# Values six slots behind with eight buffers, first norms and pair weights made in the expert block, output bias awaited at its first use

**Trace summary.** One profiled execution on the slowest core, in us unless ns is written; L12 is line 12 of the kernel. 1 busy time (PEld: TensorE's weight loads), 2 busy tenths in 40 slices (PEclk: granted clock), 3 DMA queues, 4 the chain that ended last, 5 costly groups with the idle time before them and its releaser, 6 DMA issues.

```text
span 1281.8 us, 31138 instructions
## 1 busy us (share of the span) xinstructions
PE 1173.2 (92%) x11813; PEld 760.7 (59%) x11820; DVE 803.8 (63%) x2017; ACT 674.6 (53%) x1375; POOL 818.2 (64%) x1098
## 2 busy tenths in 40 slices
PE   4899688998885979999999999999999999999997
PEld 2344455568562646665766665666666576666665
DVE  3777347723556558668658757757866865865552
ACT  2533142335412436656656656665665665666665
POOL 1778200040503577887887888878878788788886
PEclk9999679998987989999999999999999999999998
DMA  8200200022101421030130112103103013012101
GB/s 332 84 1 1 74 1 1 1 66 74 43 1 43 97 71 24 21 84 10 43 76 18 43 44 51 43 19 75 40 6 84 11 43 77 17 43 50 29 2 34
DMA packets 74752, 60.09 MB, mean 47 GB/s; under 512 B 38950, under 2 KB 69162, under 8 KB 73516
## 3 DMA queue, kind: packets, MB, share of 16 engines
q1 hardware_dynamic: 73580, 56.02, 17.0%
q0 software_dynamic: 1024, 2.09, 0.6%
HBM read 19.70 MB, written 4.72 MB: 19 GB/s over the span
## 4 chain that ended last, share of the span: by engine, by line
PE 58%; POOL 4%; ACT 3%; DVE 2%; issue 1%; DMA 1%; SPq 1%; DVEq 0%; POOLq 0%
PE S L1711 8%; PE S L1712 8%; PE S L1713 8%; PE A L1701 8%; PE O L1725 5%; PE O L1723 5%; PE O L1726 5%; PE M L1692 2%; POOL plow L1446 2%; PE M L1669 2%; PE M L1671 2%; PE M L1670 2%; PE M L1684 1%; ACT prob L1921 1%; ACT otok L1935 1%
## 5 line engine op out<-in xcount | busy, mean ns | idle before, releaser
L1446 POOL TENSOR_TENSOR plow<-prob 128x512 f16<-128x512 f32 (+3 forms) x640 | 582.6, 923 | 132.1 <-ACT prob L1921 110.3
L1921 ACT ACTIVATE prob<-S,keep_sigma 128x512 f32<-128x512 f32 (+3 forms) x640 | 383.2, 625 | 295.4 <-PE S L1713 295.3
L2021 DVE CUSTOM_DVE_ANT_0 junk<-A,mask_rows,part 128x512 bf16<-128x512 f32 (+3 forms) x384 | 249.9, 651 | 122.5 <-PE A L1701 86.5
L1723 PE MATMUL O<-V,prob 128*128 128x65 f16 x2176 | 234.1, 193 | 8.0 <-POOL plow L1446 8.0
L1725 PE MATMUL O<-V,prob 128*128 128x64 f16 x2176 | 233.8, 195 | 0.0
L1726 PE MATMUL O<-V,plow 128*128 128x65 f16 x2176 | 232.9, 192 | 0.0
L1711 PE MATMUL S<-rows 97*128 97x512 f16 (+3 forms) x640 | 223.4, 349 | 3.0 <-ACT prob L1921 2.4
L1723 PEld LDWEIGHTS O<-V,prob 128*128 128x128 bf16 x2176 | 203.5, 97 | 34.7 <-issue 6.4
L1712 PE MATMUL S<-rows 96*128 96x512 f16 (+3 forms) x640 | 222.8, 348 | 0.0
L1713 PE MATMUL S<-rows 96*128 96x512 f16 (+3 forms) x640 | 218.5, 346 | 0.0
L1725 PEld LDWEIGHTS O<-V,prob 128*128 128x128 bf16 x2176 | 202.6, 97 | 19.8 <-issue 0.3
(11 more groups left out here) (342 smaller groups left out, 1866.5 us busy)
## 6 DMA issues: line engine op xcount, KB each, us to landing
rows<-stage_rows SPq DMA_DIRECT2D x64, 256.0 KB, 3.3
V<-stage_v SPq DMA_DIRECT2D x16, 516.0 KB, 4.5
W<-in_W SPq DMA_DIRECT2D x2, 2048.0 KB
shifted<-turned SPq DMA_DIRECT2D x32, 128.0 KB, 2.2
rows<-stage_pos SPq DMA_DIRECT2D x64, 64.0 KB, 2.9
w<-in_w SPq DMA_DIRECT2D x2, 1024.0 KB
xe_rows<-zero SPq DMA_DIRECT2D x1, 1280.0 KB, 9.3
ye_rows<-xe SPq DMA_DIRECT2D x5, 256.0 KB, 3.0
```

The lines of the kernel that those rows point to most:

```text
L1446: pool.tensor_tensor(plow[:, k % PB, 0:w], full, full.bitcast(BF16).rearrange("p (q e) -> p q e", e=2)[:, :, 1], ALU.subtract).then_inc(s_ ...
L1723: pe.matmul(both, high[:, cs, 1], vh[h][:, j, 0:HS + 1], start=(j == 0 and s == 0), stop=False, skip_group_check=True)
L1921: act.activation(prob[:, k % PB, 0:w], S[k % 2][:, 0:w], ACT.Exp, scale=sigma[:, 2 * p + h:2 * p + h + 1]).then_inc(s_exp, 1)
L2021: dve.tensor_tensor_reduce(junk[:, g % 2, 0:w], A[g % 2][:, 0:w], add, -1.0, before, ALU.add, ALU.min, out).then_inc(s_max, 1)
```

**Old kernel.**

| what | us |
|---|---|
| time, median of 3 runs (1287.46 to 1288.64) | 1287.62 |
| the profiled execution: its own time, its span | 1283.69, 1281.8 |
| busy in the span: PE, POOL, DVE, ACT | 1173.2, 818.2, 803.8, 674.6 |
| PE busy in 370 to 387 us (expert block's end) | 8.84 of 17 |
| PE busy in 387 to 418 us (attention block's start) | 3.06 + 8.12 + 5.93 of 31 |
| PE busy in 418 to 446 us (first row scores, feed-forward) | 18.00 + 8.72 of 28 |
| PE busy in 446 to 457 us (first slots) | 3.71 of 11 |
| PE busy in 470 to 572 us (about one pair of heads) | 100.60 of 102 |
| first projection matmul (391.39 us), idle for the pair weights | 1.08 |

**Computes.**

```python
x = L0_attn_x                                    # (1, 2048, 128)
xn = _layernorm(x, axis=-1)
s = _L0_attn_ref(xn, ...)                        # ends in 4 dense experts, gated
g = _silu(_L0_ffn_ref(xn, ...))                  # 16 routed experts, capacity 160
x = x + s * g
xn = _layernorm(x, axis=-1)
s = _L1_attn_ref(xn, ...)
g = _silu(_L1_ffn_ref(xn, ...))
return x + s * g

def _L1_attn_ref(input, qkv, q_bias, positional, out_kernel, out_bias):
    w = qkv * (3.0 * x * h * n) ** (-0.25)
    q, k, v = jnp.einsum('bsx,xAnh->Abnsh', input, w)
    q = q + q_bias[:, None, :]
    a = jnp.einsum('bnqh,bnkh->bnqk', q, k) * h ** (-0.5)
    emb = jnp.einsum('sf,fnh->nsh', sins, positional * FREQS ** (-0.5))
    pos_scores = jnp.einsum('bnqh,nvh->bnqv', q, emb) * h ** (-0.5)
    a = a + relative_causal(pos_scores)
    a = jax.nn.softmax(jnp.where(mask, a, NEG_INF), axis=-1)
    o = jnp.einsum('bnqk,bnkh->bqnh', a, v).reshape(b, s, n * h)
    return o @ (out_kernel * (fan_in * fan_out) ** (-0.25)) + out_bias

def _L1_ffn_ref(x, W_r, W_k, W_v, mu_r, mu_k):   # x_prev is x shifted by one token
    r = sigmoid((mu_r * x + (1 - mu_r) * x_prev) @ W_r.T)
    k = (mu_k * x + (1 - mu_k) * x_prev) @ W_k.T
    return r * (square(relu(k)) @ W_v.T)
```

**Modification.** The values run six slots behind the scores (four before), with eight buffers of `prob` and `plow` (six). The last slots of each pair's plan that hang on DRAIN move with it: the projections of the next pair begin at slot 8 (6 before), while the position joins keep slot 11. In the expert block VectorE takes the third chunk's sum, statistics and the first norms, and then the scales, before it adds expert group 14 (before: group 15, scales first). GpSimd scales and splits the first pair's weights there, and the `mu` complement is made there; in `attention1` those three are gone. VectorE waits for the output bias ahead of the first projection sum instead of ahead of the slot loop. `ffw` is loaded first. To make room, `stats`, `mv` and small scale tiles share other tiles' memory, and `mu` and `pair_w` are kept across the blocks.

```diff
 SLOTS = 2 * NB
-PB = 6
-DRAIN = 4
+PB = 8
+DRAIN = 6
 SCALE = DRAIN + 3
...
             sp.dma_start(keep["angle"][:], dram["angle"]).then_inc(s_angle, 16)
+            sp.dma_start(keep["mu"][:, 0, :], dram["mu"]).then_inc(s_mu, 16)
             sp.wait_ge(s_zero, 1)
...
                                         bounds_check=SLOT_ROWS - 1, oob_is_err=False).then_inc(s_ga, 16)
+
+            first = slice(0, P)
+            pool.wait_ge(s_by, 1)
+            for by, w in ((by_qc, wq), (by_k, wk)):
+                v = w[:, first].rearrange("p (h d) -> p h d", d=HS)
+                pool.tensor_tensor(v, v, by[:, 0:2].unsqueeze(2).to_broadcast([P, 2, HS]), ALU.mult)
+            for s in range(2):
+                v = wpos[:, first].rearrange("p (s h f) -> p s h f", s=2, h=2)[:, s]
+                ins = pool.tensor_tensor(v, v, by_pos[:, 0:2].unsqueeze(2).to_broadcast([P, 2, FREQS]), ALU.mult)
+            ins.then_inc(s_w0, 1)
+            pool.wait_ge(s_w0, 1)
+            pool.wait_ge(s_rn, 1)
+            for k, w in enumerate((wq, wk, wpos, wv)):
+                ins = pool.tensor_copy(pair_w[:, k, 0, :], w[:, first])
+            ins.then_inc(s_w0h, 1)
+            pool.wait_ge(s_w0h, 1)
+            for k, w in enumerate((wq, wk, wpos, wv)):
+                ins = pool.tensor_tensor(pair_w[:, k, 1, :], w[:, first], pair_w[:, k, 0, :], ALU.subtract)
+            ins.then_inc(s_w0l, 1)
+            pool.wait_ge(s_w0l, 1)
 
...
                 dve.tensor_scalar(by_k, by_k, C_QKV * K_TOP, None, ALU.mult)
-                step(dve.tensor_scalar(by_qc, by_q[:], C_QKV, None, ALU.mult))
+                dve.tensor_scalar(by_qc, by_q[:], C_QKV, None, ALU.mult).then_inc(s_by, 1)
+                dve.wait_ge(s_by, 1)
                 for h in range(2):
...
                     dve.tensor_scalar(top2[:], top2[:], 1e-30, None, ALU.max).then_inc(s_hr1, 1)
-                elif n == ROUTED_AT + 5:
-                    scales()
                     x1(2)
...
                     early_norms1()
+                    scales()
                 add(n)
...
             x1(NC - 1)
+            dve.wait_ge(s_mu, 16)
+            step(dve.tensor_scalar(keep["mu"][:, 1, :], keep["mu"][:, 0, :], -1.0, 1.0, ALU.mult, ALU.add))
 
...
 
+            sp.dma_start(ffw[:], dram["ffw"]).then_inc(s_ffw, 16)
             for h in (0, 1):
...
                 sp.dma_start(rows[h][RH:KR, KHI, :], dram["unit_row"]).then_inc(s_table, 16)
-            sp.dma_start(ffw[:], dram["ffw"]).then_inc(s_ffw, 16)
-            sp.dma_start(mu[:], dram["mu"]).then_inc(s_ffw, 16)
             sp.dma_start(mask_rows[:], dram["mask_rows"]).then_inc(s_mask, 16)
...
         def _(pool):
-            def weights(p, p_next, first):
-
-                if not first:
-
-                    pool.wait_ge(s_item, base_n + PER * p)
+            def weights(p, p_next):
+
+                pool.wait_ge(s_item, base_n + PER * p)
                 at = slice(p_next * P, (p_next + 1) * P)
...
                 ins.then_inc(s_wh, 1)
-                pool.wait_ge(s_wh, p_next + 1)
+                pool.wait_ge(s_wh, p_next)
                 for k, w in enumerate((wq, wk, wpos, wv)):
...
 
-                pool.wait_ge(s_ffw, 32)
-                pool.wait_ge(s_mu, 1)
+                pool.wait_ge(s_ffw, 16)
                 for k in range(2):
...
 
-            scaled_weights(0, 1)
-            pool.wait_ge(s_scaled, 1)
-            weights(0, 0, True)
             for h in (0, 1):
...
                 if kind in ("q", "k", "pos"):
-                    if kind == "pos" and c == 0:
-                        pe.wait_ge(s_pair, p + 2)
+                    if kind == "pos" and c == 0 and not ahead(p):
+                        pe.wait_ge(s_pair, p + 1)
                     if ahead(p) and kind == "pos":
...
                 elif kind == "project":
+                    if p == 0 and rel < 0:
+                        dve.wait_ge(s_bias, 16)
                     s = acc[:, TPC * c:TPC * (c + 1), :]
...
                     first_item(*x)
-                if c == 2:
-                    dve.wait_ge(s_ffw, 32)
-                    dve.tensor_scalar(mu_rest[:], mu[:], -1.0, 1.0, ALU.mult, ALU.add).then_inc(s_mu, 1)
             dve.wait_ge(s_mask, 16)
...
```

More of the change, by code:

```diff
@@ L203, in mixer0 @@
         inv, inv_rep = sb("inv0", [P, TPC * MH]), sb("inv_rep0", [P, CW])
-        den, attn, og = sb("den0", [P, CW]), sb("attn0", [P, CW]), sb("og0", [P, CW])
+        den, attn, og = sb("den0", [P, CW]), sb("attn0", [P, CW]), keep["pair_w"]
         def banks(name, n):
@@ L637, in sem @@
             return ctx.enter_context(nc.semaphore(name))
-        stats, mv = sb("stats0b", [P, NT, 6]), sb("mv0b", [P, NT, 2])
+        stats, mv = keep["stats"], keep["mv"]
         vare, std, rstd, newt = (sb(n + "0b", [P, NT]) for n in ("vare", "std", "rstd", "newt"))
@@ L686, in experts0 @@
         s_angle, s_ln1, s_root1 = sem("angles_loaded"), sem("ln_var1"), sem("ln_sqrt1")
+        s_mu, s_by, s_w0, s_w0h, s_w0l = (sem(n) for n in ("mu_loaded", "factors_made", "first_scaled", "first_high", "first_low"))
         wq, wk, wv, wo, wpos, bpos, bq, ones, sigma = (keep[n] for n in ("wq", "wk", "wv", "wo", "wpos", "bpos", "bq", "ones", "sigma"))
@@ L700, in experts0 @@
         stats1, mv1, rstd1 = keep["stats"], keep["mv"], keep["rstd"]
+        pair_w = keep["pair_w"][:].bitcast(F16).rearrange("p (k h q) -> p k h q", k=4, h=2)
         free = W2[:].rearrange("p e b d -> p (e b d)")
         sqk, sqq, sqp = (free[:, k * KV:(k + 1) * KV] for k in range(3))
-        top2, top = sb("top2", [P, 3, HEADS]), sb("top", [P, 3, HEADS])
-        bias_top = sb("bias_top", [P, 2, HEADS])
-        bound, g_inv, by_q = (sb(n, [P, HEADS]) for n in ("bound", "g_inv", "by_q"))
+        top2, top, bias_top = rdiff[:, 0:3, :], rdiff[:, 3:6, :], rdiff[:, 6:8, :]
+        bound, g_inv, by_q = (rdiff[:, k, :] for k in (8, 9, 10))
         XC = XT_ // TPC
@@ L1325, in attention1 @@
         stage_v = sb("stage_v", [P, NT, 2, VW], F16)
-        pair_w = sb("pair_w", [P, 4, 2, P], F16)
+        pair_w = keep["pair_w"][:].bitcast(F16).rearrange("p (k h q) -> p k h q", k=4, h=2)
         xh, xl = sb("xh", [P, T], F16), sb("xl", [P, T], F16)
@@ L1342, in attention1 @@
         xn = gate
-        ffw, mu, mu_rest = sb("ffw", [P, 3, D]), sb("mu", [P, 2]), sb("mu_rest", [P, 2])
+        ffw, mu, mu_rest = sb("ffw", [P, 3, D]), keep["mu"][:, 0, :], keep["mu"][:, 1, :]
         w_mix = sb("w_mix", [P, 2, 2, D])
@@ L1359, in attention1 @@
         s_turn, s_pad, s_xT = sem("xn_turned"), sem("first_column"), sem("x_chunks")
-        s_scaled, s_out_w, s_mu, s_mix = sem("weights_scaled"), sem("out_weights_scaled"), sem("mu_rest_made"), sem("ffn_weights")
+        s_scaled, s_out_w, s_mix = sem("weights_scaled"), sem("out_weights_scaled"), sem("ffn_weights")
         s_ff, s_ffo, s_kact = sem("ffn_sums"), sem("ffn_out"), sem("k_act")
@@ L1635, in _ @@
                                ALU.mult).then_inc(s_out_w, 1)
-            pool.wait_ge(s_scaled, 2)
+            pool.wait_ge(s_scaled, 1)
             def pair(p, last):
                 if not last:
-                    weights(p, p + 1, False)
+                    weights(p, p + 1)
                 for n in range(SLOTS):
@@ L2094, in _ @@
             high = highs[0]
-            dve.wait_ge(s_bias, 16)
             def inverted(p, m):
@@ L2163 @@
            ("x_tok", [P, NT, D], F32), ("stats", [P, NT, 6], F32), ("mv", [P, NT, 2], F32),
-           ("rstd", [P, NT], F32), ("by", [P, 3, HEADS], F32), ("ncol", [P, PAIRS], F32)]
+           ("rstd", [P, NT], F32), ("by", [P, 3, HEADS], F32), ("ncol", [P, PAIRS], F32),
+           ("mu", [P, 2, 2], F32), ("pair_w", [P, CW], F32)]
 SCRATCH = [("xe_rows", [SLOT_ROWS, D]), ("ye_rows", [SLOT_ROWS, D])]
```

**Forecast.** TensorE was taken to bound the slot loop (busy 100.60 of 102 us), leaving the hand-over and a few loop waits to win. 5 + 6 + 6 + 6 - 2 = 21, plus about 2, gave 1265 us, range 1255 to 1274.

**After the run.** The edit saved 1.6% of the run time.

| | before | after |
|---|---|---|
| time, us (median of 4 runs; lowest to highest) | 1287.54 (1286.58 to 1288.64) | 1265.28 (1263.24 to 1267.32) |
| the profiled execution: time, span | 1283.69, 1281.8 | 1263.24, 1261.2 |

The ratio is 0.984, with a 95% interval of 0.981 to 0.987: the kernel is faster, by 20.6 us by the ratio ((1 - 0.984) x 1287.5) and by 22.3 us by the medians.

The account below looks back on a forecast made before the run.

Parts of the forecast that it names:

- Expert block: Before the last add: VectorE's 7.8 us of work fits its idle 8.03 us, add starts near 379.2; 5 us gained.
- Start of the attention block: GpSimd's wait for the mu complement delays the first rows; about 5 us gained, 1 to 2 more from the clock.
- Output bias: Bias wait moved to slot 13 is covered, though values may wait for GpSimd's first tiles; counted as 6 us gained.
- Loop: Slot loop: TensorE waits 8.0 us for plow in 15 waits; two more slots of lead take about 6.
- Joins: Seven pairs: positions projected later, joins keep slot 11, so VectorE may wait for the shift's DMA; 2 us subtracted.
- Drain and clock: Added after the 21 us sum: about 2 us more gained from drain and clock.

**Why the prediction was right, and where its terms were off.**

The forecast was 1265 us, as a sum of six terms; 1265.28 us was measured. The cause is stated first: the change takes idle time from TensorE in two places of about equal size, the hand-over between the two blocks and the slot loop, in which the value sums follow their score tile by a lag of some slots. With the whole hand-over between the blocks put back, and the rest kept, the kernel took 1272.89 us, 0.9907 of the kernel before; with the slot loop (lag, buffers, bias wait) put back it took 1274.75 us, 0.9918; the change has 0.984. That is 8.6 and 10.0 us of 20.6, so the parts add up, to within their intervals (each is known to 4 or 5 us). How each half divides among its edits is less sure.

Point by point, with sizes from the two traces where no run is named:

- **Expert block, 5 us forecast: right.** The forecast compared VectorE's idle time before the add of group 14 (8.03 us) with the work that stood behind it (7.8 us), and said that the last add would then follow TensorE at about 379.2. It starts at 379.47, and the attention block starts 4.54 us earlier. With this order alone put back the block started 5.6 us later than with the change, of which 2.3 were left at the first slot and 3.7 at the last pair; the time was 1270.17 us, ratio 0.988.
- **Start of the attention block, 6 us forecast, 1 to 2 of it from the clock: right in mechanism, somewhat large.** The forecast read TensorE's 5.3 us wait for the rows' DMA as GpSimd's wait for the mu complement, several steps upstream. With the complement put back alone that DMA wait came back (4.9 us) and the first row score moved from 407.69 to 412.85. From the block's start to the first row score 5.7 us were won; 1.0 was lost again before slot 0, so 4.7 remain. The part from the clock is not seen: TensorE worked 21.4 us at half clock between 380 and 463 us before and 22.1 us after. With the complement alone put back no loss shows in the time (1265.86 us), so the 4.7 us rest on the traces and on the whole hand-over's 8.6.
- **Output bias, 6 us forecast: this term was too large.** TensorE's 7.0 us wait for VectorE did go, and slot 4 starts 7.5 us further ahead than slot 0 does. But the first pair as a whole won 3.4 us, part of it from the lag. The forecast had named the reason, that GpSimd's first low part is no earlier than the end of the old wait, and gave it too little weight: the low part `plow`, which GpSimd makes from the exponentials, starts 8.2 us after slot 0's score in both kernels (455.33 - 447.14, 446.07 - 437.91), and the first values now wait 2.3 us for it. Until then GpSimd is busy: after the last gate it clears a tile (1.80 us), scales the output weights (1.89) and makes the next pair's weights (about 2.6). Nor did the slow clock go with the long wait: TensorE works 5.7 us at half clock around the first values, against 5.6 before. With the bias wait put back alone the loop ran 4.2 us later from slot 16 on, while the time hardly moved (1266.5 us); so about 4 us is what one trace shows, and the times show less.
- **Loop, 6 us forecast for the lag: right in mechanism, close in size.** GpSimd makes the next pair's weights for 2.6 us between the last tile of a pair and the first of the next; four slots of lead did not cover that, six do. Pairs 1 to 6 took 103.26 us each or 1 us more before (two of them), and take 102.04 after, 102.85 in pair 1; that is 8.5 us. With four slots and all eight buffers the kernel took 1270.69 us, 5.4 us above the change by the ratios, and pairs 1 to 6 took 6.6 us more than with the change. There TensorE waits 1.1 us a pair for `plow` and 0.3 for the exponential; with six slots it waits 0.4 a pair, before a projection. Eight buffers without the longer lag leave the wait. The two longer pairs before, in which TensorE waited for row maxima, do not come back with four slots, so 6.6 us is the lag's part and the other 2 us stay unexplained.
- **Joins, 2 us of loss forecast: seen, and nearer 4.** The positions are projected two slots later while their joins keep slot 11, so VectorE waits for the shift's DMA: 3.5 us in seven pairs, 1.1 and 1.4 of it in the first two. TensorE loses 0.96 us from it in the first pair and 0.29 in the second, and 0.37 in each of seven pairs before a query projection, whose accumulator VectorE frees late; with four slots and eight buffers this last wait does not occur. That is 3.8 us, and the 6.6 and 8.5 us above are net of most of it. This term was read from traces; that the joins make VectorE late at the query projection is not shown, and moving them was not tried.
- **Drain and clock, 2 us forecast: wrong.** The last pair is 0.6 us longer than before, and TensorE's wait for the last outputs is 2.3 us instead of 1.4. A longer lag gave nothing at the end, and the clock, as said, gave nothing either.

So the total was right because terms that were too large (bias, drain and clock) stood against one that was too small: the loop, net of the joins, was put at 4 us and gave 6.6 to 8.5. The places were read rightly; that the sum came out within 0.3 us is luck. The terms add up to 23 us, while the kernels lie 20.6 us apart by the ratio and 22.3 by the medians.

**What to carry to other kernels.**

Where an engine idles before one step of a serial hand-over and works just behind it, compare the two lengths: 7.8 us of work went into 8.03 us of idle time, and the end of the block followed. When one wait is removed, look for the next engine that is not ready (here GpSimd, 8.2 us after the first score) and credit only the difference: a 7.0 us wait went and a 2.3 us wait came, and the work behind either ran at half clock. Where a producer has a burst at a fixed place (2.6 us of weights at each pair's start), what covered it here is a longer lag of the consumer in the program order; more buffers at the old lag did not.

**What was not expected of the hardware.**

A short wait in the loop cost more than its length. In the kernel with the mu complement put back, the shift's DMA landed late in pair 1, and along the chain of waits (join, inverted sums, scaled outputs, exponential) TensorE stood idle for 1.71 us; its granted clock was then half for a stretch. The chain from 555 to 572 us (start, length, what):

```profile
562.06 4.14 DMA shifted<-turned
...
566.23 0.04 DVE shifted L2015
...
567.54 0.18 DVE rsum L2120
...
568.73 0.59 ACT prob L1939
...
569.37 0.39 PE S L1729
```

The windows of the same execution (stretch, its length, busy time and instructions of each engine, granted clock, DMA share, GB/s):

```profile
566.00:570.00 4.00, 2.29 (x33) 1.34 (x32) 3.60 (x7) 2.09 (x6) 1.69 (x3) 1.00 0.00 1
570.00:573.40 3.40, 3.40 (x28) 1.97 (x27) 2.44 (x6) 0.69 (x1) 2.60 (x3) 0.50 0.00 0
573.40:576.80 3.40, 3.40 (x29) 1.80 (x27) 2.44 (x8) 1.67 (x4) 1.81 (x2) 1.00 0.22 45
```

TensorE is busy for the whole of the second stretch, at 1.2 GHz in place of 2.4. Its 512-column matmuls lie 0.43 us apart there (570.47, 570.90) against 0.21 before (567.07, 567.28). That pair took 105.89 us (549.94 to 655.83), 3.0 more than the same pair of the changed kernel (102.85), of which the idle time itself explains 1.4 (1.71 - 0.29). The 3.4 us of work at half clock would take 1.7 us at full clock, an estimate from these rows, so the slow stretch explains about as much again. The Trainium skill, page "TensorE: Matmul & The Clock Gate", section "What's actually happening", says that the clock has a throttled and a full state and that the engine's recent activity decides between them. This trace agrees: the clock reads 1.00 or 0.50 and fell after idle time. It would also fit the spread of the times, since that execution was the slowest of its kernel (1270.67 us, the others 1261.5 to 1266.12); that is argued, not shown.
